# Second attention's preparation inside its own program, x loaded by batch; LoRA first products and masks of the next chunk ahead of a chunk's last products

### What does this kernel compute?

```python
def _L1_cond_ref(x, emb, W_emb, b_emb, g_norm, W_qkv, g_q, g_k, W_out):
    scale_shift = emb @ W_emb + b_emb
    scale, shift = jnp.split(scale_shift, 2, axis=-1)
    xn = _rms_norm(x, g_norm) * (1.0 + scale) + shift
    qkv = xn @ W_qkv
    ...  # 16 heads of 32, q and k rms-normed with g_q and g_k, softmax, times v
    return o + o @ W_out

def _L1_ffn_ref(x, Wg, Wu, Wd, Wr, Ag, Bg, Au, Bu, Ad, Bd):
    gate_base = xf @ Wg.T;  up_base = xf @ Wu.T
    base_out = jax.nn.silu(gate_base) * up_base @ Wd.T
    ...  # router: softmax, the best 2 of 8 experts
    def expert_step(acc, params):
        g_lora = xf @ Ag_e.T @ Bg_e.T * SCALING
        u_lora = xf @ Au_e.T @ Bu_e.T * SCALING
        h = jax.nn.silu(gate_base + g_lora) * (up_base + u_lora)
        d_delta = h @ Ad_e.T @ Bd_e.T * SCALING
        return (acc + d_delta * we[:, None], None)
    return (base_out + acc).reshape(b, s, d)
```

### Which lines change?

In the second attention the preparation loses its program: its work stands at the head of the attention's instruction lists. SP loads the condition and two vectors first, then x of batch 0 alone, both halves of W_emb into `XTh` and the first two thirds of W_qkv into `XTl` (both tiles are free until the first batch's result), the small vectors, the last third, x of the other batches and W_out. PE makes the products with W_emb's first half before `xt0` and those with the second half behind `xt1`. DVE takes the modulation and the low parts of W_qkv in its step `xt0` of the first batch. A new step `others` behind the first batch's `v1` holds what only the other batches need: their squares, W_out's split, their 1/rms. A new step `all_set` waits for the last of it. POOL's ones in `V[1]` follow W_out's split.

In the second experts the products of line 1655 and the masks of line 1661 become functions of their own. For the next chunk PE issues the former in the last round, ahead of its only work there (`z` of kind 2, tile 10), and the latter behind it, ahead of the products of line 1738. DVE makes `al`, `MK`, `MW` and `M` of the next chunk between `z`'s sum and the result rows. On PE chunk 7 becomes straight code too, and on DVE chunk 7 too.

```diff
--- before.py
+++ after.py
     b0, b1 = Batch(0, 0), Batch(0, 1)
-    walk([(m,) for m in pre + values], opening, b1=b0, b2=b0)
+    walk([(m,) for m in pre + values] + [("others",)], opening, b1=b0, b2=b0)
     walk([("nat", s) for s in range(c.slots)] + [("shift",)], opening, b1=b0)
+    walk([("all_set",)], opening, b2=b0)
     walk([(m,) for m in pre], opening, b2=b1)
...
+                sp.dma_start(cn, cond).then_inc(p_in, 16)
+                sp.dma_start(vrow[0:2 * KF, :], b_emb.rearrange("(k p) -> k p", p=P)).then_inc(p_in, 16)
+                sp.dma_start(vrow[2 * KF:3 * KF, :], g_norm.rearrange("(k p) -> k p", p=P)).then_inc(p_in, 16)
+                load_x(0)
+                for i in range(2):
+                    load_w(4 + i, emb[i], w_emb[:, i * T0:(i + 1) * T0])
+                for i in range(2):
+                    load_w(i, ws[i], w_qkv[:, i * T0:(i + 1) * T0])
...
+                load_w(2, ws[2], w_qkv[:, 2 * T0:3 * T0])
+                for b in range(1, NB):
+                    load_x(b)
+                load_w(3, ws[3], w_out)
...
+                pe.wait_ge(vec_set, 2)
+                emb_products(0)
...
+                def after_x(n, uses):
+                    x_turned(n, uses, 1)
+                    if n.first:
+                        emb_products(1)
...
+                    if n.first and t == 0:
+                        pe.wait_ge(w_lo, j + 1)
...
+                def others(n):
+                    for b in range(1, NB):
+                        squares(b)
+                    w_split(3)
+                    act.wait_ge(var_set, 4)
+                    nc.scalar.activation(rstd[:, 2:NT], rstd[:, 2:NT], ACT.Sqrt).then_inc(rstd_set, 1)
+
+                squares(0)
+                act.wait_ge(var_set, 2)
+                nc.scalar.activation(rstd[:, 0:2], rstd[:, 0:2], ACT.Sqrt).then_inc(rstd_set, 1)
+                for i in range(3):
+                    w_split(i)
+                act.wait_ge(mod_step, 4)
...
+                def others(n):
+                    w_split(3)
+                    variance(2, NT, 2)
...
+                    if n.first and u == 0:
+                        modulation()
+                        for i in range(3):
+                            w_split(i)
+                        dve.wait_ge(ones_set, 3)
                     dve.wait_ge(xn_hi, 2 * n.idx + u + 1)
...
+                def a_products(n, seen):
+
                     toks = bass.ds(n * CH, CH)
-                    X = (g.XTh, g.XTl)
-
-                    pe.wait_ge(mult, NI * n + 3)
-                    if first:
-                        pe.wait_ge(agu_in, 32)
+                    pe.wait_ge(mult, seen)
...
+                def masks(n):
+
                     pe.wait_ge(ex_done, n + 1)
+                    pe.wait_ge(mult, NI * n + 3)
...
                     for i in range(FT + 3):
+                        if i == FT + 2 and not last:
+                            a_products(n + 1, NI * n + NUM[2, FT - 2] + 4)
...
+                    if not last:
+                        masks(n + 1)
                     pe.wait_ge(z_split, n + 2)
...
-                chunk(0, True)
-                with pe.Fori(1, NB) as n:
-                    chunk(n, False)
+                pe.wait_ge(agu_in, 32)
+                a_products(0, 3)
+                masks(0)
+                chunk(0, True, False)
+                with pe.Fori(1, NB - 1) as n:
+                    chunk(n, False, False)
+                chunk(NB - 1, False, True)
...
+                prepare(0)
+                with dve.Fori(0, NB - 1) as n:
+                    items(n)
+                    prepare(n + 1)
+                    results(n)
+                items(NB - 1)
+                results(NB - 1)
```

More of the change, by code:

```diff
@@ L1175, in layer1_attention @@
         CL = sb("CL", [P, KF, S0], F16)
-        p_in, p_act, p_dve, p_pe = sem("p_in"), sem("p_act"), sem("p_dve"), sem("p_pe")
-        q_in = [sem(f"q_in{i}") for i in range(6)]
-        p_sq = sem("p_sq")
+        p_in, w_hi, w_lo, turned, emb_made = sem("p_in"), sem("w_hi"), sem("w_lo"), sem("turned"), sem("emb_made")
+        x_in, q_in = [sem(f"x_in{b}") for b in range(NB)], [sem(f"q_in{i}") for i in range(6)]
+        squared, var_set, rstd_set = sem("squared"), sem("var_set"), sem("rstd_set")
+        g_in = sem("g_in")
+        vec_set, mod_step, ones_set = sem("vec_set"), sem("mod_step"), sem("ones_set")
         begun, xn_hi, qk_hi = sem("begun"), sem("xn_hi"), sem("qk_hi")
@@ new lines, in layer1_attention @@
+        spare = [half[:, :, :].rearrange("p k s -> p (k s)").bitcast(F32)[:, 4 * i * T0:4 * (i + 1) * T0].rearrange("p (k f) -> p k f", k=KF)
+                 for half in (g.XTh, g.XTl) for i in range(2)]
+        emb = spare[0:2]
+        ws = spare[2:4] + [QK[:, :, :, :].rearrange("p a b f -> p (a b) f"),
+                           a.V[1][:, :, :, :].rearrange("p t h d -> p (t h d)").rearrange("p (k f) -> p k f", k=KF)]
+        high = [wqh[:, :, i * T0:(i + 1) * T0] for i in range(3)] + [woh[:, :, :]]
@@ L1283, in layer1_attention @@
+        low = [wql[:, :, i * T0:(i + 1) * T0] for i in range(3)] + [wol[:, :, :]]
+        cn = a.CS[0:NB, 0:2, :].rearrange("b a f -> b (a f)")
+        vrow = a.CS[0:3 * KF, 2, 0:P]
+        condT, vec = sb("condT", [P, KF, NB], F32), sb("vec", [P, 3, KF], F32)
         pre = ("xs", "xt0", "xt1", "q0", "k0", "q1", "k1", "square0", "sum0", "square1", "sum1", "norm", "root", "scale", "qk")
@@ L1291, in _ @@
                 rows = lambda n: a.assemble(pool, n, a.B, a.b_in, (H[1], H[1], L[1]))
+                for k, buf in enumerate((a.B[0][96:97, :, :], a.B[1][96:97, :, :], a.V[0][:, :, :, :])):
+                    nc.gpsimd.memset(buf, 1.0).then_inc(ones_set, 1)
+                    pool.wait_ge(ones_set, k + 1)
                 rows(Batch(0, 0))
+                pool.wait_ge(w_lo, 4)
+                nc.gpsimd.memset(a.V[1][:, :, :, :], 1.0).then_inc(ones_set, 1)
+                pool.wait_ge(ones_set, 4)
                 rows(Batch(0, 1))
@@ L1370, in _, with squares, w_split @@
             def _(act):
+                def squares(b):
+                    act.wait_ge(x_in[b], 16)
+                    for t in (2 * b, 2 * b + 1):
+                        if t >= 4:
+                            act.wait_ge(squared, t - 3)
+                        nc.scalar.activation(a.EX[t % 4][:, :], g.x1[:, t, :], ACT.Square,
+                                             accum_out=rstd[:, t:t + 1]).then_inc(squared, 1)
+                def w_split(i):
+                    act.wait_ge(q_in[i], 16)
+                    nc.scalar.activation(high[i], ws[i], ACT.Copy, scale=WS).then_inc(w_hi, 1)
+                def others(n):
[10 more added lines that the diff above has]
+                act.wait_ge(mod_step, 4)
                 def square(n, t):
@@ L1522, in table @@
                              "scale": scale, "qk": lambda n: pre_qk(n, uses, chain),
+                             "others": others, "all_set": lambda n: dve.wait_ge(ones_set, 4),
                              "sum0": lambda n: sums(n, chain, 0), "sum1": lambda n: sums(n, chain, 1),
@@ L1663, in chunk @@
                     mm.then_inc(masks_made, 1)
+                def chunk(n, first, last):
+                    toks = bass.ds(n * CH, CH)
                     def base(f):
```

161 lines of the change are left out of this document (61 added, 100 removed).

### What did one profiled run look like?

One profiled execution on the slowest core, in us unless ns is written; L12 is line 12 of the kernel. 1 busy time (PEld: TensorE's weight loads), 2 busy tenths in 40 slices (PEclk: granted clock), 3 DMA queues, 4 the chain that ended last, 5 costly groups with the idle time before them and its releaser, 6 DMA issues. The chain is left out here.

```text
span 2083.4 us, 31783 instructions
## 1 busy us (share of the span) xinstructions
PE 1654.0 (79%) x10238; PEld 959.6 (46%) x10238; DVE 1077.9 (52%) x1990; ACT 584.3 (28%) x1094; POOL 277.4 (13%) x343
## 2 busy tenths in 40 slices
PE   5788888886018999726677787787799999999998
PEld 1222323222005555422334444444678777777776
DVE  5455555552544453314355545554556665666565
ACT  0333333443233231131343333333112111111111
POOL 3111111100642222221110111110000000000000
PEclk7899999998559999956699898999899999999999
DMA  4122222100789996351110111110660000000000
GB/s 152 46 57 57 56 56 56 41 11 11 279 293 218 194 238 126 54 203 31 31 41 12 41 30 41 41 41 22 115 122 1 10 10 0 10 10 0 10 10 10
DMA packets 195363, 145.24 MB, mean 70 GB/s; under 512 B 126381, under 2 KB 163009, under 8 KB 195225
## 3 DMA queue, kind: packets, MB, share of 16 engines
q1 hardware_dynamic: 178888, 109.84, 20.6%
q0 software_dynamic: 15632, 34.30, 7.7%
q10 hardware_dynamic: 768, 0.13, 0.0%
HBM read 50.95 MB, written 41.56 MB: 44 GB/s over the span
## 5 line engine op out<-in xcount | busy, mean ns | idle before, releaser
L1678 PE MATMUL d_bank<-XTh,d_wgu 128*128 (+1 forms) x1408 | 243.6, 273 | 1.0 <-DMA d_wgu<-gu_rows 1.0
L1757 ACT ACTIVATE d_SG<-d_bank 128x256 f32<-128x256 f32 x264 | 101.4, 384 | 382.6 <-PE d_bank L1678 303.1
L300 DVE TENSOR_REDUCE a_NM<-a_bn 128x1 f32<-128x512 f32 x256 | 163.4, 686 | 85.5 <-PE a_bn L214 82.2
L1816 DVE SCALAR_TENSOR_TENSOR d_HF<-d_bank,d_SG 128x256 f32<-128x256 f32 x264 | 112.2, 425 | 172.8 <-ACT d_SG L1757 154.5
L1678 PE MATMUL d_bank<-XTl,d_wgu 128*128 (+1 forms) x704 | 191.9, 273 | 0.0
L282 ACT ACTIVATE a_EX<-a_bt 128x512 f32<-128x512 f32 x256 | 143.9, 596 | 151.0 <-PE a_bt L233 150.5
L967 PE MATMUL b_G<-b_wgh,R 128*128 x312 | 77.9, 318 | 106.3 <-issue 106.3
L1678 PEld LDWEIGHTS d_bank<-XTh,d_wgu 128*128 128x128 f16 x1408 | 137.8, 98 | 18.0 <-issue 1.5
L251 PE MATMUL a_bc<-a_EX,a_V 128*64 128x512 f32 x512 | 143.8, 641 | 0.0
L214 PE MATMUL a_bn<-a_B,a_A 97*128 97x512 f16 x256 | 99.6, 421 | 46.9 <-DVE a_NM L300 28.8
L1823 DVE TENSOR_TENSOR d_H_l<-d_HF,d_H_h 128x256 f16<-128x256 f32 x264 | 112.4, 426 | 9.3 <-DVE d_H_h L1821 0.4
(11 more groups left out here) (293 smaller groups left out, 3225.0 us busy)
## 6 DMA issues: line engine op xcount, KB each, us to landing
b_stage<-in_L_ffn_w_gate SPq DMA_DIRECT2D x8, 704.0 KB, 6.9
b_stage<-in_L_ffn_w_up SPq DMA_DIRECT2D x8, 704.0 KB, 7.1
a_xb<-in_x SPq DMA_DIRECT2D x8, 512.0 KB, 3.6
a_A<-a_H SPq DMA_DIRECT2D x64, 64.0 KB, 2.9
a_B<-a_H POOLq DMA_DIRECT2D x64, 64.0 KB, 2.6
a_CT<-a_CS SPq DMA_DIRECT2D x32, 128.0 KB
b_stage<-in_L_ffn_w_down SPq DMA_DIRECT2D x8, 512.0 KB
x<-x_rows SPq DMA_DIRECT2D x1, 4096.0 KB, 13.9
```

Source lines behind the costliest of these rows:

```text
L300: self.nc.vector.tensor_reduce(self.NM[:, s * cols:(s + 1) * cols], self.bn[s % 2][:, :].rearrange("p (k n) -> p k n", k=cols), AX, ALU.ma ...
L1678: mm = MM(b[:, w * CH:(w + 1) * CH], wgu[:, f, w, KF * s + k, :], X[m][:, k, toks], start=(w == 0 and k == 0 and i == 0), stop=(k == KF - ...
L1757: nc.scalar.activation(SG[k % 3][:, :], GU[(f + 3) % 4][:, 0:CH], ACT.Silu, scale=1.0 / WS).then_inc(silu, 1)
L1816: V.scalar_tensor_tensor(out=HF[:, :], in0=b[:, CH:2 * CH], scalar=1.0 / WS, in1=SG[k % 3][:, :], op0=ALU.mult, op1=ALU.mult).then_inc(mul ...
```

### How fast was the old version?

| what | us |
|---|---|
| median of 3 runs (lowest, highest) | 2084.22 (2082.23, 2089.66) |
| the profiled execution's own time | 2085.56 |
| span of its trace, first to last instruction | 2083.4 |
| preparation's program begins, in the span | 889.26 |
| first projection of the second attention | 946.94 |
| second experts' program begins | about 1471 |

### What was expected?

Bounds: engines waiting in a row at the second attention's opening; PE, with boundary waits and clock falls, in the second experts. 23.8 + 14.0 + 10.0 = 47.8 us off, from the median 2036.4, stated as 2037; range about 2031 to 2052.

### Did it help?

Change in run time: -2.3%.

| | before | after |
|---|---|---|
| median of 4 runs each (lowest, highest) | 2083.22 (2081.03, 2089.66) | 2037.38 (2033.11, 2038.68) |
| the profiled execution's own time | 2085.56 | 2036.38 |
| span of its trace | 2083.4 | 2034.6 |
| second attention's lists begin | 889.26 | 888.85 |
| first projection | 946.94 | 920.48 |

The ratio of after to before is 0.9771, with a 95% interval of 0.9745 to 0.9798: the changed kernel is faster, and its median lies 0.4 us above the predicted 2037. The sum agrees better than its terms, as the marks of the table show. They split the span's 48.8 us into 0.4 ahead of the opening, 24.9 from there to the first maxima (94.74 before, 69.85 after), 2.8 from the maxima to the experts, and 20.7 inside the experts (611.63 before, 590.90 after).

The account below looks back on a forecast made before the run.

Parts of the forecast that it names:

- Term 1: Second attention's opening: first projection 24.2 us earlier, 23.8 gained after `others` uses up DVE's cover; range 20 to 27.
- a wait for ACT's split: Sign at the opening: if right, DVE's first maxima come without a wait of several us for ACT's root or split.
- Term 2: Order at the second experts' chunk boundaries: base products begin 2.0 us earlier at each of 7 boundaries, 14.0 in all.
- `z`'s start to the last products is 2.60: Boundary step: `z` begins at 1705.09, so last products start at 1707.69, with the 0.87 of masks fitting that wait.
- Term 3: Clock at the second experts' boundaries: shorter PE stillness keeps it from falling, saving 6 x 1.67 = 10.0 us.
- the case that held: Boundary from chunk 2 to 3 in the kernel before, where the granted clock was 1.00 despite a longer stillness.
- The jump: Rival at the boundaries: DVE becomes late behind its loop jump, up to 9 us, time 2046; chance 0.05.
- the two bounds kept for it: DVE lateness behind its jump: 0.3 us by the nearer row, 1.3 at the far bound; 0 was taken.
- Slower loads: Rivals at the opening's loads: half the gain given back, 2049, chance 0.10; or slower than before, 2095, chance 0.02.
- That the reordering does nothing: Rival at the boundaries: PE waits for DVE at line 1655's products anyway; 2061; chance 0.04, shared with mixed cases.

Follow-up runs that it names:

- experts_only: Changed kernel with the attention's changes taken back, keeping only those in the second experts; 2066.11 us, ratio 0.992 to the kernel before.
- opening_only: Changed kernel with the experts' changes taken back, keeping only those in the second attention; 2061.62 us, ratio 0.9894 to the kernel before.
- x_first: Changed kernel with all eight loads of x ahead of W_emb in SP's queue, instead of batch 0's alone; 2049.18 us.
- split_first: Changed kernel with DVE's low parts of the first two thirds of W_qkv ahead of the modulation instead of behind it; 2036.07 us.
- copy_mid: Changed kernel with GpSimd's copy for the next chunk moved from right behind the masks to mid-chunk; 2034.55 us.
- masks_behind: Changed kernel with the next chunk's mask transposes put back behind the last products, LoRA first products left ahead of z; 2038.83 us.
- products_behind: Changed kernel with the next chunk's LoRA first products put back behind the last products, masks left ahead of them; 2062.63 us.
- both_mended: Changed kernel with both GpSimd's copy in mid-chunk and DVE's first two low parts of W_qkv ahead of the modulation; 2028.97 us.

### Why was the prediction right, and where its steps were off?

**Term 1, 23.8 predicted, 24.9 measured.** The mechanism held. W_emb's products began 7.5 us behind the lists' start (8.3 predicted), and the second half ended 22.9 behind it (24.1). Behind them stood the modulation, three low parts and x's low part in a row on DVE, and the projection came at 31.6 (33.4). So the projection gained 26.05 instead of 24.2; the 0.8 on the first load is the largest piece of the difference. Up to the maxima 1.16 of this was lost again, not 0.4, and the maxima did not come without a wait for ACT's split, as the prediction would have it: the row at 956.13 has DVE waiting 2.58 for ACT's high part of W_out, and the maxima follow 0.28 behind the end of its low part. The length of `others` was as worked out (ACT's squares and high part run from 945.62 to 956.10, 10.5 us). What was off is where it begins: ACT's last work on k stands 24.56 behind the first projection (945.04 less 920.48) and stood 23.68 behind it, 0.88 less. The windows show why. Two of after, from the first projection on:

```profile
920.48:922.48 2.00, 2.00 (x5) 0.69 (x6) 0.00 (x0) 0.00 (x0) 0.00 (x0) 0.50 0.03 11
922.48:924.48 2.00, 2.00 (x6) 0.73 (x5) 0.00 (x0) 0.00 (x0) 0.00 (x0) 0.50 0.00 0
```

and the second of the two, of before:

```profile
948.94:950.94 2.00, 2.00 (x8) 0.84 (x7) 0.00 (x0) 0.00 (x0) 0.00 (x0) 0.73 0.00 0
```

The projections begin at the lower clock in both, and in after they stay there longer. PE had idled 8.72 us ahead of them in after and 3.92 before, but that doesn't explain it. In the first 6 us from the first projection on the granted clock is 0.74 before and 0.60 in after, while it is 0.55 in `experts_only`, where PE had idled 3.93, and 0.69 in `opening_only`, where it had idled 8.72. ACT's last work on k stands 24.88 behind the projection in `experts_only`, though its attention is that of before, with 23.68. So the 0.88 is scatter between traces. Counted from ACT's last work on k, where `others` begins, the maxima come 13.66 later in after and 13.38 before: `others` itself took back 0.28.

That about 11 us of this term are the order of the loads is shown by `x_first`. What the prediction did not see is that DVE's 13.40 us of idleness ahead of the modulation had room for two low parts; `split_first` shows 3.2 us there.

**Term 2, 14.0 predicted.** Between clean boundaries the period went from 73.10 to 70.93: 2.17 for each, 15.2 for seven, instead of 2.0 and 14.0. The sum had PE begin the 24 products when the last `z` product ahead of them ends, 0.27 after its start; they begin 0.11 after it (1739.72 and 1739.83), which is 0.16 of the 0.17 more. The step that failed is "`z`'s start to the last products is 2.60", which I carried over from the earlier trace rows as if nothing else ran there. The masks, put into that wait, let GpSimd start its copy in it, and the cast in the middle of the wait became 0.81 longer, at six boundaries: 4.9 us lost. `copy_mid` shows the cause. I had priced POOL for the opening and not here, though the copy waits for just the masks that were moved.

The Trainium skill, "SBUF — State Buffer", section "SBUF: two separate sides", says that VectorE and GpSimd share one port pair as an exclusive lock, held for a whole instruction, and that the later one stands still. The trace agrees: the cast starts 0.08 behind the copy and ends 0.14 behind the copy's end. In `experts_only` it starts 0.16 behind the copy, takes 1.03 and ends 0.15 behind the copy's end, which makes the periods there 71.67 instead of 71.74. By the same section VectorE work takes the pair only in a mode with two ports, or with two inputs in SBUF against GpSimd work that reads SBUF. The cast of `masks_behind`, whose input lies in PSUM, took 0.69 beside a copy as without one; in which mode these casts ran, no row shows.

**Term 3, 10.0 predicted, 10.0 measured.** The clock held at all boundaries of after, so the 1.67 us were gained six times. The reason I gave, that one stillness of about half the length is nearer to the case that held, was borne out, though by a wait of 2.03 instead of 1.4. `masks_behind` held over 2.10 at all seven boundaries; `products_behind` fell at all six that have both waits at full length, where the kernel before fell at six of seven. But `x_first` fell once over a single 2.03. So a single wait of 1.96 to 2.10 held at 30 of the 31 boundaries that have one in the kernels run here; it is not wholly safe, and what tips it stays open; at 1.2 us, in `copy_mid` and `both_mended`, the clock held at every boundary.

**The rivals.** The jump cost nothing: in after the first item waits for ACT, 0.75 us, and in `products_behind`, where it is late, it begins at 1690.08 with no idle time behind the result rows in front of the jump. So the two bounds kept for it, 0.3 and 1.3 us a boundary, were both too high. By the rule on fetching that the prediction took from the Trainium skill, "Runtime: NRT & Kernel Launch", section "Instruction fetch mechanics", a jump stalls when its target lies outside what has been fetched. The trace shows no stall at this jump; whether its target had been fetched no run here shows. Slower loads did not come: W_emb was early. That the reordering does nothing is refuted by the 2.17.

**Unpredicted, 2.8 us** between the maxima and the experts. 2.1 of it lie in one stretch of the attention, between two `xs` of DVE 71.91 us apart before (1030.03 to 1101.94) and 69.81 after (1004.70 to 1074.51), where the granted clock rose earlier: 0.50 and 0.70 in the two windows of 4 us from 1046 on before, 0.57 and 1.00 in those from 1020.67 on after. Over all kernels run here the stretch from projection to experts takes 522.0 to 525.2, with 523.2 for after and 524.8 for before, and from the maxima to the experts 484.4 to 487.8: 485.0 for after and 487.8 for before, but 485.2 for `experts_only`, which has the attention of before, and 487.7 for `split_first`, which has the new one. So the 2.8 is scatter, and no gain of the change.

So the total of 48.8 is 47.8 with +1.1 in the opening, +1.2 on the order, −4.9 by the copy, and +3.6 of the rest: 0.4 ahead of the lists, 2.8 of scatter, 0.4 at the experts' first and last chunk. The agreement to 0.4 us is partly luck, since an overlooked loss and an unearned gain nearly cancel. Between the medians the gain is 45.8, 2.0 less than the sum's 47.8: runs of the kernel before lie up to 8.6 us apart (2081.03 to 2089.66).

### What carries over to other kernels?

When work is moved into another engine's wait, follow what its end releases: the masks were free there, but the copy that they released ran into the one small instruction that the wait was for. A rearranged opening is best read as one row per engine, with each engine's longest idle time checked for work that is ready and stands behind it; that found 3.2 us more. Where the scatter of unchanged stretches is as large as the effect, compare marks inside a trace instead of medians.

### What did the runs show of the hardware that was not expected?

- A VectorE cast of 128x256 from SBUF to SBUF took 1.10 us beside GpSimd's copy of 128x1024 and 0.29 without it. In the opening a 128x2 operation (the row at 895.10) took 0.85 beside GpSimd's fill of 4096 elements, where the same line on 128x14 took 0.17 with GpSimd idle (`opening_only`, at 959.12). A VectorE cast of 128x512 that reads PSUM was not slowed by the copy (0.69 beside it in `masks_behind`, 0.68 without it in after).
- The granted clock held at all boundaries with a single wait of 1.2 us and at 30 of 31 with one of 1.96 to 2.10. With a wait of 1.13 and one of 2.03 to 2.10, and 0.3 us of products, or these and 1.04 of transposes, between them, it fell at 18 of 20 boundaries; at the one with 1.13 and 1.23 it held. A fall cost 1.67 us in the kernel before, in `opening_only` and in `x_first`.
- A loop's jump on VectorE, with the next instruction ready, left no idle time in the trace of `products_behind` (1690.08, ahead of the end of the result rows at 1690.16).
